# Fewer routing and spline operations, a second layer that runs 16 steps behind, and bias writes ahead of the cell tanh, in a two-layer LSTM and feed-forward kernel

## The chip, the cores and the metric

The kernel runs on one core of one Trainium2 chip. The metric is the device time of one execution in microseconds (us). The kernel before takes 355.48 us, the median of three runs (355.35 to 355.50).

## What is computed

The input x has 16 sequences of 128 time steps, each a vector of 128. Two layers follow one another, and each adds its result to x:

```python
x = x + L0_ffn(L0_lstm(x, h0=cond))      # LSTM, then a routed feed-forward net
x = x + L1_ffn(L1_lstm(x, h0=cond))      # LSTM, then a feed-forward net

# one LSTM step, both layers
preact = x_t @ Wx + b + prev_h @ Wh
next_c = sigmoid(f) * prev_c + sigmoid(i) * tanh(g)
next_h = sigmoid(o) * tanh(next_c)

# L0_ffn: q = routing of a token to one of 64 tiles (8 clusters of 8)
cluster_idx = argmax(calibrate(xf @ cluster_sigs.T))      # first of the largest
local_idx   = argmax(calibrate(tile scores of that cluster))
comp = tanh(gelu(xf @ compress_w1 + b1) @ compress_w2 + b2)
hh   = relu(comp[0] * w1[0] + comp[1] * w1[1] + b1)       # 16 values, rows of the tile
mag  = hh . w2 + b2
y    = layernorm(xf + mag * direction[tile] * output_scale) * gamma + beta

# L1_ffn
s = x @ Win + bin;  h = relu(s[..., None] * W1 + b1);  g = (h * W2).sum() + b2
out = g @ Wout + bout
```

`calibrate` takes a sigmoid of the score, finds the interval between two of eight knots in which it falls, and interpolates.

## The kernel before

Time is cut into 16 chunks of 8 steps. A chunk has 8 x 16 = 128 tokens, one for each partition. The program is a run of 20 rounds. In round r the first layer's LSTM runs its chunk r, its feed-forward net works on chunk r-1, the second layer's LSTM runs 18 steps behind the first (`LAG1 = 2`), and the second net works on chunks r-3 and r-4.

A round is 16 half-steps. Even half-steps belong to the LSTM of the first layer and odd ones to that of the second. Each half-step is the same loop over four engines: PE adds `prev_h @ Wh` to a PSUM bank in 20 small matmuls (L500; 12 with the float16 high part of h, 8 with its low part), ACT takes a tanh of the four gates (L704), DVE mixes (L940) and forms the cell (L947), ACT takes its tanh (L708), DVE writes the high part of h (L953, `h_high`) and h itself (L958, `h_now`), and POOL forms the low part (L394, `h_low`). The two LSTMs are two independent loops that share the four engines, so one can work while the other waits.

All else is fitted into gaps of that pattern by tables of places. A place (h, k) is in half-step h, at point k. On DVE point 0 stands between the mixing and the cell, point 1 between the cell and `h_high`, points 2 and 3 behind `h_now`. On ACT and POOL point 0 stands ahead of the cell tanh or of `h_low`, point 1 behind it. On PE there is one point, behind the 20 matmuls of the half-step. Every engine works strictly in the order of its own list, so an operation that waits holds up everything behind it on its engine. PE's 20 matmuls of half-step h+2 need the `h_high` of half-step h.

What the change touches:

- The routing (`ROUTE_AT`, 23 operations on DVE): one that makes a sigmoid out of ScalarE's tanh, six of `calibrate` for the clusters, four of `first_of_largest`, two that pick the cluster's tile scores, then six and four again. POOL multiplies the two masks out into a one-hot row (L413), PE turns it over (L621), ACT copies it (L749), PE gathers the tile's row (L533).
- The spline and the norm (`SPLINE_AT`, 9 operations on DVE): three for the hidden values, one for `mag2`, one for `y2`, then the statistics. `var_eps` (L1078) is made on DVE, `rstd` (L421) on POOL as a power, `x1_tok` (L1086) on DVE out of `rstd`. PE turns `x1_tok` over (L640) and adds `x1 @ Wx` of the second layer in four float32 parts (L476), as it does for the first layer.
- The second net: PE's product with `win2b` (L527) and with `wout2` (L590) use the same PSUM tile `ps_d`, so L527 waits (`o_ready`) until DVE has read the output of the chunk before out of it (L1103, `o_tok`). POOL adds the constant part of the output ahead of that (L429, `x1_keep`), out of a product made once.
- The bias writes (L699): ACT writes the biases into the next PSUM bank in two halves for each layer, at point 1.

Of the kernel before, what the change touches and what calls it, by code (L numbers as in the profile page):

```python
# [7 lines left out]
ALU = mybir.AluOpType  # L8
ACT = mybir.ActivationFunctionType
# [10 lines left out]
KNOTS = 8  # L20
# [22 lines left out]
LAG1 = 2  # L43
# [80 lines left out]
def build(nc, io, out):  # L124
    with ExitStack() as ctx:
# [22 lines left out]
        ones1 = sb("ones1", [1, TOK])  # L148
# [18 lines left out]
        slopes = sb("slopes", [128, KNOTS])  # L167
        kpos = sb("kpos", [128, KNOTS])
# [66 lines left out]
        x1_tok = sb("x1_tok", [TOK, D])  # L235
        x1_keep = [sb(f"x1_keep{p}", [TOK, D]) for p in range(2)]
# [21 lines left out]
        const_ready = sem("const_ready")  # L258
        pool_step = sem("pool_step")
# [11 lines left out]
        const_ps_ready, ffn1_const_ready = sem("const_ps_ready"), sem("ffn1_const_ready")  # L271
# [18 lines left out]
        x1_ready, x1_kept = sem("x1_ready"), sem("x1_kept")  # L290
# [27 lines left out]
        def _(sp):  # L318
# [4 lines left out]
            sp.dma_start(bias3[:, :], row("L0_ffn_compress_b1").to_broadcast([3, CH])).then_inc(w_bias, 16)  # L323
# [30 lines left out]
            sp.dma_start(kb2[:, :], column("L1_ffn_b2")).then_inc(w_ffn1, 16)  # L354
            sp.dma_start(bout[:, :], row("L1_ffn_bout")).then_inc(w_ffn1, 16)
# [18 lines left out]
        def _(pool):  # L374
# [787 lines left out]
```

## Time and profile before

| | us |
|---|---|
| median of 3 runs | 355.48 |
| the profiled execution's own time | 355.54 |
| its span, first to last instruction | 353.7 |
| PE matmul busy | 294.2 |
| PE weight load busy | 253.7 |
| DVE busy | 284.6 |
| ACT busy | 197.6 |
| POOL busy | 92.5 |

The span leaves out 1.84 us of the execution's time (355.54 less 353.70). Busy times of matmuls include their way through the array, and those of DVE the way through its pipeline, so an engine can start its next operation before the busy time of the last has ended. The engines are at the full clock throughout.

### The profile page before, as it was taken

To read this page: it belongs to the slowest core of one execution; us is meant where nothing else is said; L and a number is where in the kernel's file an instruction comes from. 1 tells how busy PE (TensorE), PEld (TensorE's weight loads), DVE (VectorE), ACT (ScalarE), POOL (GpSimd) and SP (SyncE) were. 2 spreads that over 40 slices of the span, in tenths; PEclk is the share of its full clock that TensorE was granted. 3 is DMA by queue.
4 is the path that set the end of the run, shared out by engine and by line. 5 is a ranking of instruction groups with operands and counts; after the bars stand their busy time and mean duration, and the time that the engine had idled before them with its cause. 6 is when DMAs were issued, how large, how long until landed. Compare 5 with 4: busy or idle time off the path is not lost.

```text
span 353.7 us, 14939 instructions
## 1 busy us (share of the span) xinstructions
PE 294.2 (83%) x5727; PEld 253.7 (72%) x5727; DVE 284.6 (80%) x1834; ACT 197.6 (56%) x859; POOL 92.5 (26%) x369
## 2 busy tenths in 40 slices
PE   5356789999999999999999999999999998766541
PEld 4344577879797878787878878797979786644430
DVE  3478677789888988898898989898988898876353
ACT  3423344566666666565656565666666665644444
POOL 2040214142323223322323231324132323221110
DMA  3310000000000000000000000000000000000000
GB/s 88 88 21 3 9 3 10 2 12 2 4 19 3 17 6 17 2 20 2 19 4 18 2 19 2 18 5 8 12 4 19 9 5 9 2 10 1 9 3 15
DMA packets 8256, 4.58 MB, mean 13 GB/s; under 512 B 2975, under 2 KB 7672, under 8 KB 8184
## 3 DMA queue, kind: packets, MB, share of 16 engines
q1 hardware_dynamic: 8024, 3.36, 3.7%
q8 instruction: 45, 0.74, 0.9%
q10 hardware_dynamic: 160, 0.27, 0.2%
q14 instruction: 27, 0.22, 0.2%
HBM read 2.57 MB, written 1.05 MB: 10 GB/s over the span
## 4 chain that ended last, share of the span: by engine, by line
DVE 44%; PE 26%; ACT 14%; POOL 6%; issue 6%; SPq 2%; DMA 1%; ACTq 0%; DVEq 0%
PE pre L500 17%; DVE mixed L940 8%; DVE gates L947 7%; PE pre L476 5%; ACT cell_tanh L708 5%; DVE h_high L953 5%; ACT gates L704 4%; DVE inner L1046 3%; ACT relus L716 3%; POOL rstd L421 3%; POOL one_hot L413 3%; DVE h_now L958 2%; DVE seg L984 2%; DVE gate_v L992 2%; DVE seg L988 2%
## 5 line engine op out<-in xcount | busy, mean ns | idle before, releaser
L500 PEld LDWEIGHTS pre<-h_high,whb 128*128 128x128 bf16 x3048 | 113.6, 107 | 66.8 <-DVE h_high L953 60.6
L500 PE MATMUL pre<-h_high,whb 128*128 128x16 f16 x3048 | 126.8, 177 | 31.6 <-DVE h_high L953 29.3
L394 POOL TENSOR_TENSOR h_low<-h_now,h_high 128x16 f16<-128x16 f32 x256 | 56.7, 221 | 238.7 <-DVE h_now L958 238.7
L708 ACT ACTIVATE cell_tanh<-gates 128x16 f32<-128x16 f32 x256 | 55.0, 215 | 91.7 <-DVE gates L947 87.8
L500 PE MATMUL pre<-h_low,whb 128*128 128x16 f16 x2032 | 95.6, 176 | 2.9 <-POOL h_low L394 2.9
L476 PE MATMUL pre<-x_t,wx 128*128 128x128 f32 x256 | 95.6, 485 | 1.0 <-ACT wx L674 0.6
L704 ACT ACTIVATE gates<-pre 128x64 f32<-128x64 f32 x256 | 55.1, 215 | 45.5 <-PE pre L500 38.5
L500 PEld LDWEIGHTS pre<-h_low,whb 128*128 128x128 bf16 x2032 | 74.9, 105 | 4.6 <-POOL h_low L394 4.3
L940 DVE SCALAR_TENSOR_TENSOR mixed<-gates 128x48 f32<-128x48 f32 x256 | 53.4, 209 | 26.3 <-ACT gates L704 20.3
L476 PEld LDWEIGHTS pre<-x_t,wx 128*128 128x128 f32 x256 | 63.7, 313 | 1.4 <-issue 0.7
L953 DVE TENSOR_TENSOR h_high<-mixed,cell_tanh 128x16 f16<-128x16 f32 x256 | 46.3, 181 | 19.4 <-ACT cell_tanh L708 14.0
L716 ACT ACTIVATE relus<-s,kb,kw 128x128 f32<-128x128 f32 x128 | 60.8, 482 | 0.0
L947 DVE SCALAR_TENSOR_TENSOR gates<-mixed 128x16 f32<-128x16 f32 x256 | 47.6, 186 | 5.8
L958 DVE TENSOR_TENSOR h_now<-mixed,cell_tanh 128x16 f32<-128x16 f32 x256 | 43.1, 168 | 0.0
L1046 DVE SCALAR_TENSOR_TENSOR inner<-relus,kw,inner 128x128 f32<-128x128 f32 x112 | 39.0, 348 | 1.0
L699 ACT ACTIVATE pre<-bias_q 128x256 f32<-128x256 f32 x62 | 22.7, 368 | 0.0
L590 PE MATMUL ps_d<-wout,inner 128*128 128x128 f32 x32 | 12.1, 483 | 4.5 <-DVE inner L1046 4.5
L621 PE MATMUL ps_b<-identb,one_hot 128*128 128x128 bf16 x16 | 4.2, 265 | 9.1 <-POOL one_hot L413 9.1
L590 PEld LDWEIGHTS ps_d<-wout,inner 128*128 128x128 f32 x32 | 8.1, 313 | 4.8 <-DVE inner L1046 4.8
L421 POOL TENSOR_TENSOR rstd<-var_eps,minus_half 128x1 f32<-128x1 f32 x16 | 9.5, 595 | 7.3 <-DVE var_eps L1078 7.3
L413 POOL TENSOR_TENSOR one_hot<-in_cluster,in_local 128x64 bf16<-128x64 f32 x32 | 8.7, 293 | 5.4 <-DVE in_local L1007 5.2
L621 PEld LDWEIGHTS ps_b<-identb,one_hot 128*128 128x128 bf16 x16 | 1.7, 104 | 10.3 <-issue 10.3
(165 smaller groups left out, 315.1 us busy)
## 6 DMA issues: line engine op xcount, KB each, us to landing
x_tok<-in_x SPq DMA_DIRECT2D x16, 64.0 KB
out_x<-o_tok SPq DMA_DIRECT2D x16, 64.0 KB
wh<-in_L_cond_Wh SPq DMA_DIRECT2D x2, 256.0 KB, 3.2
wx<-in_L_cond_Wx ACTq DMA_DIRECT2D x1, 256.0 KB, 3.9
wx<-in_L_cond_Wx SPq DMA_DIRECT2D x1, 256.0 KB, 4.1
beta<-in_L_ffn_norm_beta SPq DMA_DIRECT2D x1, 64.0 KB, 3.0
gamma<-in_L_ffn_norm_gamma SPq DMA_DIRECT2D x1, 64.0 KB, 3.7
table<-in_L_ffn_directions SPq DMA_DIRECT2D x2, 32.0 KB, 2.3
```

Source lines behind the costliest of these rows:

```text
L394: nc.gpsimd.tensor_tensor(h_low[l][p][:, now], h_now[l][:, :], h_high[l][p][:, now], ALU.subtract).then_inc(part_ready[l][1], 1)
L476: pe.matmul(bank, wx[l][:, g * D:(g + 1) * D], src[:, :], start=False, stop=False, skip_group_check=True)
L500: mm = pe.matmul(pre[l][p][:, q, s], whb[l][:, wp, g * D:(g + 1) * D], h_part_of(l, was, part, before), start=False, stop=True, skip_group ...
L699: nc.scalar.activation(pre[l][p][:, at].rearrange("d q s b -> d q (s b)"), bias_q[:, l, at].unsqueeze(2).to_broadcast([D, 2, TOK]), ACT.Id ...
L704: nc.scalar.activation(gates[l][:, IFO:IFO + 4], pre[l][c.parity][:, :, s], ACT.Tanh).then_inc(gates_ready[l], 1)
L708: nc.scalar.activation(cell_tanh[l][:, :], gates[l][:, CELL], ACT.Tanh, scale=0.5).then_inc(tanh_ready[l], 1)
L716: nc.scalar.activation(relus[:, j, :], s1[:, :], ACT.Relu, bias=kb1[:, j:j + 1], scale=kw1[:, j:j + 1]).then_inc(relus_ready, 1)
L940: nc.vector.scalar_tensor_tensor(out=mixed[l][:, :], in0=gates[l][:, IFO:IFO + 3], scalar=1.0, in1=gates[l][:, OPEN:CELL + 1:4], op0=ALU.a ...
L947: nc.vector.scalar_tensor_tensor(out=gates[l][:, CELL], in0=mixed[l][:, 2], scalar=0.5, in1=mixed[l][:, 1], op0=ALU.mult, op1=ALU.add).the ...
L953: nc.vector.tensor_tensor(h_high[l][c.parity][:, s * B:(s + 1) * B], mixed[l][:, 0], cell_tanh[l][:, :], ALU.mult).then_inc(part_ready[l][ ...
L958: nc.vector.tensor_tensor(h_now[l][:, :], mixed[l][:, 0], cell_tanh[l][:, :], ALU.mult).then_inc(h_ready[l], 1)
L1046: nc.vector.scalar_tensor_tensor(out=inner[:, :], in0=relus[:, j, :], scalar=kw2[:, j:j + 1], in1=inner[:, :], op0=ALU.mult, op1=ALU.add). ...
```

## The change

The routing takes 15 operations on DVE, in these ways: `calibrate` works on ScalarE's tanh directly and sums seven bent lines (away, max with 0 times the bend, sum) in place of interval tests, so three operations stand for six, twice; the sigmoid operation is gone; the two masks `in_cluster` and `in_local` are compared inside the operations that use them; and DVE writes the whole one-hot row of 128 itself. POOL makes a doubled `in_cluster` of 16 columns for that. In the spline, b2 rides as a 17th column and the output scale is multiplied into the table once, so `mag2` is gone. `var_eps` moves from DVE to POOL. The constant part of the second net's output goes into the accumulation: b2 into the first inner sum, `bout` as one more bf16 matmul behind L590. `x1_keep` is gone, and `x1_tok` has four buffers. `LAG1` is 0: the second layer runs 16 steps behind. All tables of places are new.

```diff
-LAG1 = 2
+LAG1 = 0
-ROUTE = 23
+ROUTE = 14
+ONE_HOT = ROUTE
-SPLINE_AT = [(9, 1), (9, 2), (9, 3), (10, 0), (10, 1), (10, 2), (11, 1), (12, 0), (12, 1)]
-AGGREGATE_AT = 11
+SPLINE_AT = [(7, 1), (7, 1), (7, 2), (8, 1), (8, 2), (9, 1), (10, 1)]
+AGGREGATE_AT = 9
-OUT_AT = (4, 1)
+OUT_AT = (2, 2)
-L0_X_AT = [10, 11, 12, 13]
-L1_X_AT = [15, 17, 18, 19]
+L0_X_AT = [5, 8, 9, 10]
+L1_X_AT = [12, 13, 14, 15]
-FFN1_END_AT, TURN_X_AT, FFN1_IN_AT = 4, 5, [6, 7]
-TURN_TILE_AT, GATHER_AT, TURN_X1_AT = 8, 9, 14
+FFN1_END_AT, TURN_X_AT, FFN1_IN_AT = 2, 1, [3, 4]
+TURN_TILE_AT, GATHER_AT, TURN_X1_AT = 6, 7, 11
-BIAS0_AT, BIAS1_AT = [(2, 1), (3, 1)], [(4, 1), (6, 1)]
+BIAS0_AT, BIAS1_AT = [(3, 0), (4, 0)], [(9, 0), (10, 0)]
-TILE_AT, RSTD_AT, KEEP_AT, X_BETA_AT = (7, 0), (11, 0), (8, 1), (10, 1)
+CLUSTER_AT, RSTD_AT, X_BETA_AT = (4, 0), (9, 1), (12, 1)
...
                 if (half, after) == RSTD_AT and c.real:
 
-                    pool.wait_ge(norm_step, c.count(4, 3))
+                    pool.wait_ge(norm_step, c.count(3, 2))
+                    nc.gpsimd.tensor_scalar(var_eps[:, :], mean_var[:, 1:2], 4.0 * EPS_LN, None, ALU.add).then_inc(var_ready, 1)
+                    pool.wait_ge(var_ready, c.count(1, 1))
                     nc.gpsimd.tensor_tensor(rstd[:, :], var_eps[:, :], minus_half[:, :], ALU.pow).then_inc(rstd_ready, 1)
...
                 if half == FFN1_END_AT and c2.real:
 
                     pe.wait_ge(inner_step, c2.count(HALF, HALF))
-                    pe.matmul(ps_d[:, 0:D], inner[:, :], wout2[:, :], start=True, stop=True).then_inc(ffn1_ps_ready, 1)
+                    pe.matmul(ps_d[:, 0:D], inner[:, :], wout2[:, :], start=True, stop=False, skip_group_check=True)
+                    pe.matmul(ps_d[:, 0:D], ones3[:, :], biasb[:, CH:], start=False, stop=True,
+                              skip_group_check=True).then_inc(ffn1_ps_ready, 1)
...
                 if i == 1:
-                    ins = nc.vector.tensor_tensor(seg3, away3, knotwise(slopes), ALU.mult)
+                    ins = nc.vector.scalar_tensor_tensor(out=seg3, in0=away3, scalar=0.0, in1=knotwise(bends),
+                                                         op0=ALU.max, op1=ALU.mult)
                 if i == 2:
-                    ins = nc.vector.tensor_tensor(seg3, seg3, knotwise(knots), ALU.add)
-                if i == 3:
-                    ins = nc.vector.scalar_tensor_tensor(out=seg3, in0=away3, scalar=1.0, in1=seg3, op0=ALU.is_lt, op1=ALU.mult)
-                if i == 4:
-                    ins = nc.vector.scalar_tensor_tensor(out=seg3, in0=away3, scalar=0.0, in1=seg3, op0=ALU.is_ge, op1=ALU.mult)
-                if i == 5:
                     ins = nc.vector.tensor_reduce(gate_v[:, :], seg3, AX_X, ALU.add)
...
+                    nc.vector.scalar_tensor_tensor(out=one_hot[:, :].rearrange("p (c j) -> p c j", c=2 * NC),
+                                                   in0=rank[:, :].unsqueeze(1).to_broadcast([TOK, 2 * NC, TPC]),
+                                                   scalar=rank_m[:, 1:2],
+                                                   in1=in_cluster[:, :].unsqueeze(2).to_broadcast([TOK, 2 * NC, TPC]),
+                                                   op0=ALU.is_equal, op1=ALU.mult).then_inc(one_hot_ready, 1)
...
                 if n == 3:
-                    dve.wait_ge(mag_step, c.count(5, 3))
-                    nc.vector.tensor_scalar(mag2[:, :], mag[:, :], spline[:, C_B2:C_DIR], scale2[:, :],
-                                            ALU.add, ALU.mult).then_inc(mag_step, 1)
```

On POOL, around the power of a middle round. Before, `rstd` stands ahead of the `h_low` of its own half-step 11 (ready0 is the first layer, ready1 the second):

```order
L429 TENSOR_TENSOR x_keep<-x_tok,ffn_const 128x128 [waits x1_ready,o_ready]
L394 TENSOR_TENSOR h_low_1<-h_now,h_high_1 128x16 [waits h_ready1]
L394 TENSOR_TENSOR h_low_1<-h_now,h_high_1 128x16 [waits h_ready0]
L437 TENSOR_TENSOR x_beta<-x_tok,beta 128x128 [waits x1_ready,x_loaded1]
L421 TENSOR_TENSOR rstd<-var_eps,minus_half 128x1 [waits norm_step]
L394 TENSOR_TENSOR h_low_1<-h_now,h_high_1 128x16 [waits h_ready1]
```

Now:

```order
L392 TENSOR_TENSOR h_low_1<-h_now,h_high_1 128x16 [waits h_ready0]
L392 TENSOR_TENSOR h_low_1<-h_now,h_high_1 128x16 [waits h_ready1]
L414 TENSOR_SCALAR var_eps<-mean_var 128x1 [waits norm_step]
L416 TENSOR_TENSOR rstd<-var_eps,minus_half 128x1 [waits var_ready]
L392 TENSOR_TENSOR h_low_1<-h_now,h_high_1 128x16 [waits h_ready0]
L392 TENSOR_TENSOR h_low_1<-h_now,h_high_1 128x16 [waits h_ready1]
```

The power now stands behind the `h_low` of half-step 9, in which the statistics are made, and behind an operation of its own engine that it waits for.

On DVE, the statistics and what is made of them, in the same round of the kernel after (half-steps 9 and 10):

```order
L1104 BN_AGGR mean_var<-stats 128x2
L1058 SCALAR_TENSOR_TENSOR centred<-y,mean_var,gamma 128x128 [waits norm_step]
L939 TENSOR_TENSOR h_high_1<-mixed,cell_tanh 128x16 [waits tanh_ready1]
L944 TENSOR_TENSOR h_now<-mixed,cell_tanh 128x16
L926 SCALAR_TENSOR_TENSOR mixed<-gates 128x48 [waits gates_ready0]
L933 SCALAR_TENSOR_TENSOR gates<-mixed 128x16 [waits mixed_ready0]
L1064 SCALAR_TENSOR_TENSOR x_tok<-centred,rstd,x_beta 128x128 [waits rstd_ready,norm_step]
L939 TENSOR_TENSOR h_high_1<-mixed,cell_tanh 128x16 [waits tanh_ready0]
```

`x1_tok` (x_tok in the row) stands between the cell and the `h_high` of half-step 10; before, it stood so in half-step 12, with the statistics in 11.

On PE, where the second net begins. Before, in half-step 6, two half-steps behind the output it waits for:

```order
L521 MATMUL ps_c<-identh,h_high_1 128x128 [waits mag_step]
L500 MATMUL pre_0<-h_low_0,whb 128x16 [waits part1_ready0]
L500 MATMUL pre_0<-h_low_0,whb 128x16 x7
L527 MATMUL ps_d<-h_high_1,win2b 128x128 [waits o_ready]
L527 MATMUL ps_d<-h_high_1,win2b 128x128 x2
L500 MATMUL pre_0<-h_high_0,whb 128x16 [waits part0_ready1]
```

Now, in half-step 3:

```order
L572 MATMUL ps_d<-wout,inner 128x128 [waits inner_step]
L573 MATMUL ps_d<-biasb,ones 128x128
L487 MATMUL pre_0<-h_high_0,whb 128x16 [waits part0_ready1]
L487 MATMUL pre_0<-h_high_0,whb 128x16 x11
L508 MATMUL ps_c<-identh,h_high_1 128x128 [waits mag_step]
L487 MATMUL pre_0<-h_low_0,whb 128x16 [waits part1_ready1]
L487 MATMUL pre_0<-h_low_0,whb 128x16 x7
L514 MATMUL ps_d<-h_high_1,win2b 128x128 [waits o_ready]
L514 MATMUL ps_d<-h_high_1,win2b 128x128 x2
L487 MATMUL pre_0<-h_high_0,whb 128x16 [waits part0_ready0]
```

The product with `win2b` (L514) now stands between the matmuls of half-steps 3 and 4, with the product that closes the chunk before (L572, L573) one half-step ahead. DVE reads that one out at (2, 2), behind the `h_high` that half-step 4 needs.

## Rows read from the trace of the kernel before

**Rows 1.** The page: busy time of each engine.

```profile
PE 294.2 (83%) x5727; PEld 253.7 (72%) x5727; DVE 284.6 (80%) x1834; ACT 197.6 (56%) x859; POOL 92.5 (26%) x369
```

**Rows 2.** Two stretches: start:end, length, busy PE, PEld, DVE, ACT, POOL.

```profile
46.12:307.85 261.73, 244.99 (x4930) 214.00 (x4930) 230.58 (x1532) 161.46 (x727) 76.82 (x292) 1.00 0.03 9
...
307.85:353.70 45.85, 22.33 (x383) 17.35 (x382) 25.98 (x140) 19.94 (x72) 6.06 (x23) 1.00 0.03 7
```

**Rows 3.** Timeline: start, duration, engine; the round's first table operation, twice.

```profile
158.21 0.31 ACT L736 ACTIVATE tanhs<-ps_a,half_inv_temp 128x72 f32<-128x72 f32 x1
...
176.93 0.31 ACT L736 ACTIVATE tanhs<-ps_a,half_inv_temp 128x72 f32<-128x72 f32 x1
```

**Rows 4.** Timeline: one step of the second layer alone, near the end.

```profile
333.20 0.22 ACT L704 ACTIVATE gates<-pre 128x64 f32<-128x64 f32 x1 [1.06 <-PE pre L500]
333.45 0.21 DVE L940 SCALAR_TENSOR_TENSOR mixed<-gates 128x48 f32<-128x48 f32 x1 [1.02 <-ACT gates L704]
333.70 0.17 DVE L947 SCALAR_TENSOR_TENSOR gates<-mixed 128x16 f32<-128x16 f32 x1
333.90 0.22 ACT L708 ACTIVATE cell_tanh<-gates 128x16 f32<-128x16 f32 x1 [0.48 <-DVE gates L947]
...
334.15 0.18 DVE L953 TENSOR_TENSOR h_high<-mixed,cell_tanh 128x16 f16<-128x16 f32 x1 [0.28 <-ACT cell_tanh L708]
334.24 0.17 DVE L958 TENSOR_TENSOR h_now<-mixed,cell_tanh 128x16 f32<-128x16 f32 x1
334.38 0.40 PEld L500 LDWEIGHTS pre<-h_high,whb 128*128 128x128 bf16 x12 [1.31 <-DVE h_high L953]
...
334.49 0.22 POOL L394 TENSOR_TENSOR h_low<-h_now,h_high 128x16 f16<-128x16 f32 x1 [1.35 <-DVE h_now L958]
...
335.19 0.22 ACT L704 ACTIVATE gates<-pre 128x64 f32<-128x64 f32 x1 [0.30 <-PE pre L500]
```

**Rows 5.** Timeline: gates and bias on ACT, mixing on DVE, with both layers.

```profile
159.24 0.22 ACT L704 ACTIVATE gates<-pre 128x64 f32<-128x64 f32 x1
...
159.62 0.20 DVE L940 SCALAR_TENSOR_TENSOR mixed<-gates 128x48 f32<-128x48 f32 x1
...
161.49 0.37 ACT L699 ACTIVATE pre<-bias_q 128x256 f32<-128x256 f32 x1
...
161.79 0.21 ACT L704 ACTIVATE gates<-pre 128x64 f32<-128x64 f32 x1
```

**Rows 6.** Groups by line: mean ns of one after the comma.

```profile
L986 DVE TENSOR_TENSOR seg<-seg,knots 128x64 f32<-128x64 f32 x32 | 7.2, 224 | 0.1
...
L990 DVE SCALAR_TENSOR_TENSOR seg<-away,seg 128x64 f32<-128x64 f32 x32 | 7.0, 219 | 0.1
...
L1066 DVE TENSOR_SCALAR mag<-mag,spline,scale 128x1 f32<-128x1 f32 x16 | 4.3, 270 | 0.0
```

**Rows 7.** Timeline: from the statistics to `x1_tok`, half-steps 11 and 12.

```profile
170.84 0.17 DVE L1128 BATCH_NORM_AGGREGATE mean_var<-stats 128x2 f32<-128x6 f32 x1
...
171.28 0.60 POOL L421 TENSOR_TENSOR rstd<-var_eps,minus_half 128x1 f32<-128x1 f32 x1 [0.39 <-DVE var_eps L1078]
171.30 0.17 DVE L958 TENSOR_TENSOR h_now<-mixed,cell_tanh 128x16 f32<-128x16 f32 x1
...
171.76 0.17 DVE L947 SCALAR_TENSOR_TENSOR gates<-mixed 128x16 f32<-128x16 f32 x1
171.85 0.21 POOL L394 TENSOR_TENSOR h_low<-h_now,h_high 128x16 f16<-128x16 f32 x1
...
171.99 0.35 DVE L1086 SCALAR_TENSOR_TENSOR x_tok<-centred,rstd,x_beta 128x128 f32<-128x128 f32 x1
```

**Rows 8.** Timeline: the output is read, then PE's product that waits for it.

```profile
344.22 0.18 DVE L953 TENSOR_TENSOR h_high<-mixed,cell_tanh 128x16 f16<-128x16 f32 x1 [0.28 <-ACT cell_tanh L708]
...
344.40 0.28 DVE L1103 TENSOR_TENSOR o_tok<-ps_d,x_keep 128x128 f32<-128x128 f32 x1
...
344.73 0.23 PEld L527 LDWEIGHTS ps_d<-h_high,win2b 128*128 128x128 bf16 x3 [1.17 <-DVE o_tok L1103]
```

More of the change, by code:

```diff
@@ L234, in build @@
         centred = sb("centred", [TOK, D])
-        x1_tok = sb("x1_tok", [TOK, D])
-        x1_keep = [sb(f"x1_keep{p}", [TOK, D]) for p in range(2)]
+        x1_tok = [sb(f"x1_tok{p}", [TOK, D]) for p in range(4)]
         x1_t = sb("x1_t", [D, TOK])
@@ L724, in fill @@
                     prepare_lstm1(half)
-                if here == (4, 0) and r.k is None and r.n == 1:
-                    act.wait_ge(const_ps_ready, 1)
-                    nc.scalar.activation(ffn1_const[:, :], ps_d[:, 0:D], ACT.Identity).then_inc(ffn1_const_ready, 1)
                 if here in BIAS0_AT and (r.k is not None or r.n < CHUNKS - 1):
@@ L917, in set_up @@
                     dve.wait_ge(w_table, 160)
+                    ready()
+                    done(nc.vector.tensor_scalar(table[:, C_DIR:], table[:, C_DIR:], scale2[:, :], None, ALU.mult))
                     ready()
@@ new lines, in route_step @@
+                if n < 3:
+                    calibrate(tanhs[:, 0:NC], c, n)
+                elif n < 6:
+                    first_of_largest(0, n - 3)
+                elif n == 6:
+                    nc.vector.scalar_tensor_tensor(out=sel[:, :].rearrange("p (j c) -> p c j", j=TPC),
+                                                   in0=rank[:, :].unsqueeze(2).to_broadcast([TOK, NC, TPC]),
+                                                   scalar=rank_m[:, 0:1],
+                                                   in1=tanhs[:, NC:].rearrange("p (c j) -> p c j", c=NC),
+                                                   op0=ALU.is_equal, op1=ALU.mult).then_inc(route, 1)
+                elif n == 7:
@@ L1068, in spline_step @@
                 if n == 4:
[L1070 to L1072 removed]
+                    dve.wait_ge(mag_step, c.count(4, 4))
+                    nc.vector.bn_stats(stats[:, :], y2[:, :]).then_inc(norm_step, 1)
                 if n == 5:
[L1074 removed]
@@ L1075, in spline_step @@
[L1075 to L1079 removed]
+                    dve.wait_ge(norm_step, c.count(3, 2))
                     nc.vector.scalar_tensor_tensor(out=centred[:, :], in0=y2[:, :], scalar=mean_var[:, 0:1], in1=gamma[:, :],
@@ L1081, in spline_step @@
                                                    op0=ALU.subtract, op1=ALU.mult).then_inc(norm_step, 1)
-                if n == 8:
-                    dve.wait_ge(norm_step, c.count(4, 4))
+                if n == 6:
+                    dve.wait_ge(norm_step, c.count(3, 3))
                     dve.wait_ge(rstd_ready, c.count(1, 1))
-                    nc.vector.scalar_tensor_tensor(out=x1_tok[:, :], in0=centred[:, :], scalar=rstd[:, :],
+                    nc.vector.scalar_tensor_tensor(out=x1_tok[c.quarter][:, :], in0=centred[:, :], scalar=rstd[:, :],
```

194 lines of the change are left out of this document (80 added, 114 removed).

## The prediction

> **What bounds the kernel now.** I read the engines' shares first, then the stretches, and then the timeline of one round, engine against engine. The page gives PE 83%, weight loads 72%, DVE 80% of the span [rows 1]. In the stretch in which both layers run it is PE 245.0, weight loads 214.0 and DVE 230.6 of 261.73 us, 94, 82 and 88% [rows 2]: no engine is idle for long, and none is full. The timeline shows what sets the pace. The same operation comes at 158.21 and at 176.93, so a round takes 18.72 us [rows 3], and 14 rounds of it (262.1) fill the stretch of 261.73.
>
> A round is eight steps of each LSTM. The step of one layer alone, with nothing in its way, shows its whole loop: gates 333.20, mixing +0.25, cell +0.25, tanh +0.20, `h_high` +0.25, PE +0.23, next gates +0.81, together 1.99 us, and `h_low` starts 0.25 behind `h_now` [rows 4]. Eight of these are 15.92, so each of the two loops loses 18.72 - 15.92 = 2.80 us in a round to work that stands in its way. Two kinds of loss can be seen [rows 5]: the gates begin at 159.24 and their mixing at 159.62, 0.13 later than the 0.25 of the free loop, since DVE was busy; and the gates at 161.79 stand right behind a bias write that began at 161.49 and lasts 0.37. So this kernel is bound by two chains that pass through queues in fixed order, and what a table of places does to `h_high`, PE's 20 matmuls and the mixing is what it is worth.
>
> **The lighter DVE list and the bias writes.** Three operations leave `calibrate` twice: 0.224 (adding the knots), 0.219 (one of the two interval tests) and the other test at about the same, 0.66 each time, 1.3 in both [rows 6]. The sigmoid operation and two masks go as well; each is one more operation of about 0.22 by the same rows, 0.66. The one-hot row comes to DVE, a 128 by 128 operation like the 0.35 of `x1_tok` [rows 7]. `mag2` takes 0.27 off [rows 6] and `var_eps` about 0.15. Together 1.3 + 0.66 - 0.35 + 0.42 = 2.0 us less of DVE in each round. The four bias writes fall into the 0.70 between the gates and the cell tanh [rows 4], in which ACT has room for one of 0.37, so they cost nothing there; if DVE hands the cell over late, they have more room yet. Each of them could cost a loop up to 0.3 where it stood.
>
> How much of it arrives? At the least nothing, if PE's handing over takes its place, and at the most the 2.0 of DVE and some 0.6 of ACT (two bias writes for a loop). I followed one round of the new lists by hand, half-step by half-step, with the steps of rows 4, 0.14 from a small DVE operation to the next independent one and 0.25 to one that depends on it. Outside the two new waits below I get losses of 2.3 us where 2.8 stand now: 0.5 less. The rest stays because the eight float32 x parts, the scores and the closing product still stand between PE's 20 matmuls (four x parts in a row at half-steps 12 to 15 now), and because four half-steps still carry three routing operations. I take -0.5 a round, and keep 0 and -2.6 as ends.
>
> **The first new wait: `x1_tok` for the power on POOL.** Before, the statistics at 170.84 are followed by the power at 171.28, and `x1_tok` stands at 171.99, 1.15 behind the statistics [rows 7]. The power was early, because it stood ahead of `h_low`, which is why `h_low` at 171.85 came 0.55 behind `h_now` at 171.30 instead of 0.25. Now the power stands behind `h_low` of half-step 9. I count from the cell of half-step 9: statistics +0.10, `centred` +0.35, `h_high` +0.62, `h_now` +0.71, `h_low` +0.96 to +1.17, then `var_eps` on POOL. No row has such an operation there; 0.1 to 0.22 (the 0.21 of `h_low` is the nearest row) and 0.05 to 0.2 until POOL sees its own result; I take 0.2 and 0.1. The power then runs from +1.45 to +2.05 (0.60, rows 7) and `x1_tok` begins at +2.15. Its place is between the cell and `h_high` of half-step 10, whose cell is due at +1.10 and whose `h_high` at +1.55. `x1_tok` needs 0.27 before `h_high` can start (171.99 is followed so), so `h_high` comes at +2.42 instead of +1.55: 0.87 late, 0.7 to 1.05 with the ends above. Queued behind it on DVE are that `h_high`, `h_now`, one inner sum, and the mixing of half-step 11, so the other loop is held by about 0.8 too. Both chains pay, and nothing hides it.
>
> **The second new wait: PE for the output.** `ps_d` is one tile. PE's product of half-step 3 with `win2b` has to wait until DVE has read the output of the chunk before, and DVE does this at (2, 2), behind `h_high` and `h_now` of half-step 2. The order is seen at the end of the trace: `h_high` 344.22, `o_tok` 344.40 (+0.18), PE's product 344.73 (+0.51) [rows 8]. Behind it stand PE's 20 matmuls for half-step 4, which need that same `h_high` and would start 0.23 behind it [rows 4]. With the three matmuls of the product (0.23) they start at +0.75. So this loop loses 0.5, and half-step 5 little. At the least 0.2, if half-step 3 on PE is itself that late; I take 0.55 with what it does to half-step 5. Before, two half-steps lay between, and it cost nothing.
>
> The sum for a round is -0.5 + 0.87 + 0.55 = +0.9, 19.6 in place of 18.72, and 14 x 0.9 = +12.6 us.
>
> **The ends of the program.** 128 steps of the first layer and 16 behind them stand where there were 128 and 18: two steps of a layer alone at some 2.02 (333.20 to 335.19 is 1.99 [rows 4]) go, -4.0; two steps that had the first layer alone now have both, 14 full rounds instead of 261.73, +0.4. At the end the work of the last chunk gets later: the last two inner sums of the chunk before stand behind the last step, and with them the closing product and `o_tok`. Before, `o_tok` begins 0.18 behind the last `h_high` [rows 8]. Now an inner sum (0.35), the second one and the product with its extra matmul come first, 1.5 more, and 0.1 for the last chunk's extra matmul: +1.65. The round with the second layer alone swaps one wait for the power for another, 0 within 0.7, and so does the start.
>
> **The sum.** It is made on the span, 353.70, and the execution's own time is 1.84 more. 353.70 + 12.6 - 4.0 + 0.4 + 1.65 = 364.35, and with 1.84 it is 366.2. The profiled execution (355.54) stands 0.06 above the median of 355.48, so 366 for the median, 10.5 more than before. Its own range is 360 to 371.
>
> The Trainium skill, Perfetto Trace Analysis, section Identifying the Most-Contended Engine, says to find the engine with the highest occupancy (for Tensor by weight loads) and to optimize that first. The trace has DVE ahead at 88 to 82% [rows 2], as the rule would have it, and by it taking work off DVE is the right move. It is the last rival below.
>
> The Trainium skill, SBUF — State Buffer, section SBUF: two separate sides, says that GpSimd and a DVE operation with two inputs in SBUF share a port pair and that one blocks the other. `x1_keep` gone would then return up to one such block a round, and `var_eps` on POOL could add one. No row here isolates either, and the sum above has nothing of it.
>
> **Rivals.** First, the new waits don't hold the loops: POOL's two small operations and the power end near the old 1.15, or PE reaches the product of half-step 3 so late that `o_tok` is done. Then 14 x 1.42 = 19.9 goes from the sum: 346, faster than before by 9. For it speaks that both loops already lose 2.8 a round, so some of a wait may fall where they wait anyway; against it that `h_high` is itself behind `x1_tok` in DVE's list. This ends on the other side, and decides once the two waits cost less than 0.65 a round together (0.5 gained, and 0.15 from the ends).
>
> Second, one of the waits counts fully and the other little: 366 - 8 = 358, from 354 to 361.
>
> Third, PE's handing over swallows the relief of DVE: nothing of the 0.5, so +7 and 373. For it speaks PE's 94% [rows 2], against it that it counts time in the array.
>
> Fourth, DVE alone is the bound, as the most occupied engine, and a round shrinks by the whole 2.0 us with the waits hidden: 355.5 - 28 - 2 = 325. Against it: DVE's list has 2.2 us idle a round (12% of 18.72 [rows 2]), and half-steps without routing aren't faster than 1.99.
>
> **Chances.** The forecast 0.58, first rival 0.17, second 0.13, third 0.08, fourth 0.04. The time is the forecast's. The range 348 to 373 leaves out the fourth rival, most of the first and the top of the third. A measurement of this kernel can tell 0.2%, 0.7 us, from no change. Faster: 0.17 + 0.04 + 0.03 of the second, 0.24; within 0.2%: 0.02 of the second; slower: the rest, 0.74.
>
> **What would show it.** A round (from one tanhs to the next) of 19.3 to 19.9 us. On DVE, once a round, `x1_tok` with idle time before it released by the power, 0.7 to 1.0 us, and the power starting some 1.3 us behind the statistics. On PE, idle time before the product with `win2b` released by `o_tok`. Gates no longer start right behind a bias write. From the last tanhs of the routing to the end 43 to 45 us instead of 45.85 [rows 2]. A round under 18.72, or `x1_tok` without idle time before it, would make the prediction wrong.

## The result and the profile after

| | before | after |
|---|---|---|
| median of 4 runs, us | 355.42 | 361.45 (361.43 to 361.47) |
| ratio to before, 95% interval | | 1.017 (1.0152 to 1.0187) |
| span of the profiled execution | 353.7 | 359.6 |

The kernel after is 6.0 us slower. The engines' line of its page, against [rows 1], shows that it is slower with less to do:

```profile
PE 287.1 (80%) x5739; PEld 259.0 (72%) x5739; DVE 270.6 (75%) x1677; ACT 202.5 (56%) x858; POOL 89.8 (25%) x352
```

DVE has 14 us less of busy time than before, in 157 fewer instructions. In the stretch with both layers it is 0.84 us a round (230.58 less 218.76, over 14), not the 2.0 of the prediction: that was a sum of single durations, and neighbours on DVE overlap. The stretches that answer to [rows 2] (start:end, length, then busy PE, PEld, DVE, ACT, POOL):

```profile
47.21:315.42 268.21, 238.67 (x4959) 219.93 (x4958) 218.76 (x1400) 167.32 (x729) 75.03 (x280) 1.00 0.03 9
...
315.42:359.60 44.18, 20.25 (x341) 15.59 (x341) 23.06 (x120) 18.91 (x68) 4.76 (x19) 1.00 0.03 8
```

The start is 47.21 - 46.12 = 1.1 us longer, the stretch with both layers 268.21 - 261.73 = 6.5 longer, the end 45.85 - 44.18 = 1.7 shorter. Together 5.9, the difference of the spans. The round, as in [rows 3], now takes 180.66 - 161.42 = 19.24 us in place of 18.72:

```profile
161.42 0.32 ACT L717 ACTIVATE tanhs<-ps_a,half_inv_temp 128x72 f32<-128x72 f32 x1
...
180.66 0.32 ACT L717 ACTIVATE tanhs<-ps_a,half_inv_temp 128x72 f32<-128x72 f32 x1
```

Where the round lost is told by the list of waits of the kernel after (engine, line and who released it: us in total, times, longest). Before, `x1_tok` waited for the power once, 0.3 us, and the product for the output three times, 2.2 us together:

```profile
DVE x_tok L1064 <- POOL rstd L416: 13.7, 16, 1.3
...
PE ps_b L605 <- DVE one_hot L1015: 10.3, 16, 1.7
...
PE ps_d L514 <- DVE o_tok L1079: 6.8, 14, 0.5
```

The first, 0.86 us in each of 16 chunks, is the wait for the power. The third, 0.49 in each of 14, is PE waiting for the output to be read. (The middle one, for the one-hot row, stood on POOL's L413 before, at 9.1 us, so most of it is no news.) The timeline of a middle round shows the chain of the first, against [rows 7]:

```profile
171.52 0.17 DVE L1104 BATCH_NORM_AGGREGATE mean_var<-stats 128x2 f32<-128x6 f32 x1
...
172.09 0.17 DVE L944 TENSOR_TENSOR h_now<-mixed,cell_tanh 128x16 f32<-128x16 f32 x1
...
172.33 0.21 POOL L392 TENSOR_TENSOR h_low<-h_now,h_high 128x16 f16<-128x16 f32 x1 [0.93 <-DVE h_now L944]
...
172.46 0.18 DVE L933 SCALAR_TENSOR_TENSOR gates<-mixed 128x16 f32<-128x16 f32 x1
172.52 0.22 POOL L414 TENSOR_SCALAR var_eps<-mean_var 128x1 f32<-128x1 f32 x1
172.67 0.22 ACT L692 ACTIVATE cell_tanh<-gates 128x16 f32<-128x16 f32 x1 [0.21 <-DVE gates L933]
...
172.82 0.57 POOL L416 TENSOR_TENSOR rstd<-var_eps,minus_half 128x1 f32<-128x1 f32 x1
173.18 0.20 ACT L688 ACTIVATE gates<-pre 128x64 f32<-128x64 f32 x1
173.50 0.35 DVE L1064 SCALAR_TENSOR_TENSOR x_tok<-centred,rstd,x_beta 128x128 f32<-128x128 f32 x1 [0.86 <-POOL rstd L416]
173.77 0.17 DVE L939 TENSOR_TENSOR h_high<-mixed,cell_tanh 128x16 f16<-128x16 f32 x1
...
174.20 0.20 DVE L926 SCALAR_TENSOR_TENSOR mixed<-gates 128x48 f32<-128x48 f32 x1
```

The power starts 1.30 behind the statistics (0.44 before). `x1_tok` has its place behind the cell that began at 172.46, and starts at 173.50. The `h_high` of the first layer follows at 173.77; 0.25 behind its tanh [rows 4] it would have been 172.92, so it is 0.85 late. The second layer's mixing, whose gates began at 173.18, begins 1.02 behind them instead of 0.25. One wait on DVE holds both loops. And the second wait, against [rows 8]:

```profile
182.90 0.18 DVE L939 TENSOR_TENSOR h_high<-mixed,cell_tanh 128x16 f16<-128x16 f32 x1
...
183.07 0.28 DVE L1079 TENSOR_TENSOR o_tok<-ps_d,x_tok 128x128 f32<-128x128 f32 x1
...
183.41 0.50 PE L514 MATMUL ps_d<-h_high,win2b 128*128 128x128 f16 x3 [0.52 <-DVE o_tok L1079]
```

The product starts 0.51 behind `h_high`, and behind it stand the 20 matmuls of the next half-step, the first 12 of which need nothing but `h_high`.

### The profile page after: what moved, and what is told of

It reads as the page before. It is cut to its first block, busy times and chain, and to the rows that moved or that the text cites. A ratio compares the mean times of both kernels' runs of the same rounds, so it can differ in the third digit from the quotient of the medians.

```text
span 359.6 us, 14773 instructions
## 1 busy us (share of the span) xinstructions
PE 287.1 (80%) x5739; PEld 259.0 (72%) x5739; DVE 270.6 (75%) x1677; ACT 202.5 (56%) x858; POOL 89.8 (25%) x352
## 4 chain that ended last, share of the span: by engine, by line
DVE 43%; PE 33%; ACT 8%; issue 6%; POOL 4%; SPq 2%; DMA 1%; DVEq 0%; ACTq 0%
PE pre L487 17%; PE pre L463 10%; DVE mixed L926 6%; DVE gates L933 6%; DVE h_high L939 5%; DVE h_now L944 4%; ACT gates L688 3%; DVE inner L1030 3%; POOL rstd L416 3%; ACT cell_tanh L692 2%; PE ps_b L624 2%; PE ps_d L514 2%; DVE gate_v L972 2%; DVE x_tok L1064 2%; DVE ranks L981 2%
## 5 line engine op out<-in xcount | busy, mean ns | idle before, releaser
L487 PEld LDWEIGHTS pre<-h_high,whb 128*128 128x128 bf16 x3048 | 124.2, 109 | 44.3 <-DVE h_high L939 36.0
L487 PE MATMUL pre<-h_high,whb 128*128 128x16 f16 x3048 | 129.0, 177 | 23.6 <-DVE h_high L939 23.1
L392 POOL TENSOR_TENSOR h_low<-h_now,h_high 128x16 f16<-128x16 f32 x256 | 61.0, 238 | 256.7 <-DVE h_now L944 256.7
L487 PEld LDWEIGHTS pre<-h_low,whb 128*128 128x128 bf16 x2032 | 76.1, 105 | 0.5
L939 DVE TENSOR_TENSOR h_high<-mixed,cell_tanh 128x16 f16<-128x16 f32 x256 | 44.3, 173 | 20.2 <-ACT cell_tanh L692 18.5
L624 PE MATMUL ps_b<-ident,x_tok 128*128 128x128 f32 x16 | 7.6, 476 | 13.5 <-DVE x_tok L1064 13.5
L572 PE MATMUL ps_d<-wout,inner 128*128 128x128 f32 x32 | 12.5, 494 | 6.6 <-DVE inner L1030 6.6
L1064 DVE SCALAR_TENSOR_TENSOR x_tok<-centred,rstd,x_beta 128x128 f32<-128x128 f32 x16 | 5.6, 352 | 13.7 <-POOL rstd L416 13.7
L738 ACT ACTIVATE x_t<-ps_b 128x128 f32<-128x128 f32 x16 | 4.4, 277 | 16.8 <-PE ps_b L624 16.8
L624 PEld LDWEIGHTS ps_b<-ident,x_tok 128*128 128x128 f32 x16 | 2.9, 183 | 15.2 <-DVE x_tok L1064 15.2
L514 PE MATMUL ps_d<-h_high,win2b 128*128 128x128 f16 x48 | 8.0, 304 | 6.8 <-DVE o_tok L1079 6.8
```

The source lines that it names most:

```text
L392: nc.gpsimd.tensor_tensor(h_low[l][p][:, now], h_now[l][:, :], h_high[l][p][:, now], ALU.subtract).then_inc(part_ready[l][1], 1)
L487: mm = pe.matmul(pre[l][p][:, q, s], whb[l][:, wp, g * D:(g + 1) * D], h_part_of(l, was, part, before), start=False, stop=True, skip_group ...
L939: nc.vector.tensor_tensor(h_high[l][c.parity][:, s * B:(s + 1) * B], mixed[l][:, 0], cell_tanh[l][:, :], ALU.mult).then_inc(part_ready[l][ ...
```

## The experiments

Each run was timed beside the kernel before on one chip, which was not the same chip for all. Differences to the kernel after are therefore taken through the differences to the kernel before, which took 355.35 to 355.70 in these runs and 355.42 beside the kernel after. The length of a round is read from each trace between two of the routing's tanhs, in the middle of the program.

**The two waits moved away, one by one and together.** For `x1_later`, the norm's end one half-step later:

```diff
-SPLINE_AT = [(7, 1), (7, 1), (7, 2), (8, 1), (8, 2), (9, 1), (10, 1)]
+SPLINE_AT = [(7, 1), (7, 1), (7, 2), (8, 1), (8, 2), (9, 1), (11, 1)]
-INNER_AT = [(10, 2), (11, 1), (12, 2), (13, 1), (14, 1), (15, 1), (16, 1), (16, 2)]
+INNER_AT = [(10, 1), (11, 2), (12, 2), (13, 1), (14, 1), (15, 1), (16, 1), (16, 2)]
-L1_X_AT = [12, 13, 14, 15]
+L1_X_AT = [13, 14, 15, 16]
-TURN_TILE_AT, GATHER_AT, TURN_X1_AT = 6, 7, 11
+TURN_TILE_AT, GATHER_AT, TURN_X1_AT = 6, 7, 12
-H_TOK_AT, TILE_T_AT, SPLINE_ROW_AT, X1_T_AT = (5, 1), (6, 0), (7, 0), (11, 0)
+H_TOK_AT, TILE_T_AT, SPLINE_ROW_AT, X1_T_AT = (5, 1), (6, 0), (7, 0), (12, 0)
-RELU_AT = [(8, 0), (10, 1), (12, 0), (12, 1), (13, 0), (14, 0), (15, 0), (16, 0)]
+RELU_AT = [(8, 0), (10, 1), (11, 0), (12, 1), (13, 0), (14, 0), (15, 0), (16, 0)]
```

> The kernel after with x1_tok one half-step later, at (11, 1), and with what follows from it: its transposition at 12, the second layer's x parts at 13 to 16, the first two inner sums at (10, 1) and (11, 2). Theory A (the wait of DVE for POOL's power holds both loops): x1_tok finds the power done, 0.85 us a round goes, of which 0.1 to 0.3 comes back because an x part and the scores now stand in one half-step; 361.4 - 14 x 0.65 = 352, from 349 to 355, and a round of 18.4 to 18.7. Theory B (the loops would wait there anyway, for PE's x parts): the idle time moves to other places and the time stays at 361, from 359 to 363.

Measured: 355.38, ratio 1.0 (0.999 to 1.0009), 6.0 below the kernel after, a round of 18.87. That is neither theory's number (A ended at 355, B began at 359): the wait for the power is gone from the list, 0.85, and only 0.37 a round arrived. What took the rest is what the expectation named and took too small. The timeline of this kernel around half-step 0:

```profile
157.79 0.22 PEld L502 LDWEIGHTS ps_a<-score_wb,h_high 128*128 128x128 f16 x3
157.81 0.18 DVE L939 TENSOR_TENSOR h_high<-mixed,cell_tanh 128x16 f16<-128x16 f32 x1
...
158.15 0.55 PEld L463 LDWEIGHTS pre<-x_t,wx 128*128 128x128 f32 x2
...
158.57 0.15 PEld L487 LDWEIGHTS pre<-h_high,whb 128*128 128x128 bf16 x1
```

`h_high` comes at 157.81 and would be used at 158.04; the scores and behind them the x part of half-step 16 hold PE until 158.57, 0.53 a round.

`ffn_later` moves PE's product away from the output it waits for:

```diff
-FFN1_END_AT, TURN_X_AT, FFN1_IN_AT = 2, 1, [3, 4]
+FFN1_END_AT, TURN_X_AT, FFN1_IN_AT = 2, 1, [4, 5]
-TANHS_AT, GELU_AT, X_T_AT, S1_AT = (1, 0), (1, 1), (2, 0), (5, 0)
+TANHS_AT, GELU_AT, X_T_AT, S1_AT = (1, 0), (1, 1), (2, 0), (6, 1)
```

> The kernel after with the second net's first product at half-steps 4 and 5 in place of 3 and 4, and its copy (s1) at (6, 1). Theory A (PE's wait for o_tok delays the 20 matmuls of half-step 4 and with them the first layer's loop): 0.5 us a round goes, 361.4 - 7 = 354.5, from 353 to 357. Theory B (the other loop, or the wait for the power, sets the pace, so a loop that is early waits later): 361, from 360 to 362.5.

Measured: 357.88, ratio 1.0072 (1.0057 to 1.0087), 3.5 below the kernel after, a round of 18.94. This lies in neither range and is half of what theory A had. The local wait was 0.49 and 0.30 a round came back. Counted from the round's tanhs, the gates of half-step 4 come 0.60 earlier than in the kernel after, those of half-step 5 0.21, of half-step 6 0.09, and from half-step 7 on 0.30: the rest goes where the product now stands, ahead of the x part of half-step 5.

> Both edits of x1_later and ffn_later together. Theory A (the two waits add up, as in the prediction's sum): 361.4 minus 7 minus 9 = 345, from 341 to 349, a round of 17.9 to 18.2, which is below the kernel before (355.4). Theory B (PE handing over, or DVE, takes over as soon as one wait is gone): no better than the better of the two alone, 351 or more.

Measured: 351.79, ratio 0.9901 (0.9886 to 0.9916), 9.6 below the kernel after, a round of 18.57. The two add up (6.0 + 3.5), as theory A had it, but at their measured size and not at the expected one (A's range ended at 349). The number lies in theory B's range, 351 or more, but B's condition fails: 351.8 is 3.6 better than the better of the two, where B allowed no more than the better one.

**A dose on the power.** It is made twice, the first time for nobody:

```diff
+        spare = sb("spare", [TOK, 1])
...
-                    pool.wait_ge(var_ready, c.count(1, 1))
+                    pool.wait_ge(var_ready, c.count(2, 1))
+                    nc.gpsimd.tensor_tensor(spare[:, :], var_eps[:, :], minus_half[:, :], ALU.pow).then_inc(var_ready, 1)
                     nc.gpsimd.tensor_tensor(rstd[:, :], var_eps[:, :], minus_half[:, :], ALU.pow).then_inc(rstd_ready, 1)
```

> The kernel after with the power on POOL made twice, one behind the other (the first into a tile that nobody reads): a dose of 0.6 us on the disputed wait, in each of 16 chunks. Theory A (the wait for the power is on the path of both loops, whole): 361.4 + 16 x 0.6 = 371, from 369.5 to 372, and the idle time of x1_tok grows from 0.85 to 1.45. Theory B (only part of that wait reaches the loops, as the 0.36 a round that moving x1_tok gave back might say): 0.2 to 0.4 us a round, 365 to 368.

Measured: 369.99, ratio 1.0402 (1.0386 to 1.0417), 8.3 above the kernel after. The list of waits of this kernel has, in place of 13.7:

```profile
DVE x_tok L1066 <- POOL rstd L418: 22.3, 16, 1.8
```

So 8.6 us more of waiting and 8.3 us more of time. Theory A stands: what is added to this wait goes almost wholly into the time. The dose was 0.54 a chunk in the list and not 0.6.

**The power ahead of the low part.** One number of the tables is changed:

```diff
-CLUSTER_AT, RSTD_AT, X_BETA_AT = (4, 0), (9, 1), (12, 1)
+CLUSTER_AT, RSTD_AT, X_BETA_AT = (4, 0), (9, 0), (12, 1)
```

> The kernel after with var_eps and the power at (9, 0), ahead of the low part of half-step 9, as the kernel before has them ahead of that of half-step 11. x1_tok then finds the power done within 0.2 us, and h_low of half-step 9 comes 0.2 to 0.4 later. Theory A (what x1_later lost again is the x part beside the scores in half-step 0, not the wait itself): 0.5 to 0.7 us a round goes, 352 to 354.5. Theory B (whatever comes in place of the wait costs half of it, since the two loops are then held by PE): as x1_later, 355.4 or more.

Measured: 353.53, ratio 0.9939 (0.9922 to 0.9956), 8.2 below the kernel after and below the kernel before, a round of 18.71. Theory A. With one table entry of POOL the change turns from slower to faster. The timeline of this kernel shows what is left:

```profile
168.70 0.38 POOL L414 TENSOR_SCALAR var_eps<-mean_var 128x1 f32<-128x1 f32 x1 [0.39 <-DVE mean_var L1104]
169.16 0.61 POOL L416 TENSOR_TENSOR rstd<-var_eps,minus_half 128x1 f32<-128x1 f32 x1
169.75 0.21 POOL L392 TENSOR_TENSOR h_low<-h_now,h_high 128x16 f16<-128x16 f32 x1
...
169.88 0.35 DVE L1064 SCALAR_TENSOR_TENSOR x_tok<-centred,rstd,x_beta 128x128 f32<-128x128 f32 x1 [0.33 <-POOL rstd L416]
```

The power starts 0.46 behind `var_eps`, `x1_tok` still waits 0.33, and `h_low` now stands behind the power, 0.75 behind the `h_now` of 169.00 that it needs.

**Both remedies.** `pow_ahead` and `ffn_later` together.

> pow_ahead and ffn_later together, the candidate for the fastest. The two moves of the last runs added up to 0.02 us (6.07 and 3.57 gave 9.66), so theory A: pow_ahead's time less 3.6, 348.5 to 351. Theory B (a third wait, PE for the one-hot row, holds the other loop now): less than 2 us below pow_ahead.

Measured: 349.88, ratio 0.9836 (0.9821 to 0.9851), 11.8 below the kernel after, a round of 18.40. The parts gave 8.2 and 3.5, 11.7 together. Theory A; the wait for the one-hot row, still in its list, did not take over.

**And `var_eps` back on DVE**, on top of that:

```diff
                 if n == 5:
                     dve.wait_ge(norm_step, c.count(3, 2))
+                    nc.vector.tensor_scalar(var_eps[:, :], mean_var[:, 1:2], 4.0 * EPS_LN, None, ALU.add).then_inc(var_ready, 1)
...
-                    pool.wait_ge(norm_step, c.count(3, 2))
-                    nc.gpsimd.tensor_scalar(var_eps[:, :], mean_var[:, 1:2], 4.0 * EPS_LN, None, ALU.add).then_inc(var_ready, 1)
```

> ahead_ffn (349.88) with var_eps on DVE again, ahead of centred, so that POOL has the power alone. In pow_ahead's trace var_eps takes POOL 0.38 us, the power starts 0.46 behind it, and x1_tok still waits 0.33. Theory A (POOL's chain is on the path): x1_tok waits no more, h_low of half-step 9 comes 0.3 earlier, 0.2 to 0.4 us a round, 344.5 to 347. Theory B (centred and h_high of half-step 9 come 0.15 to 0.25 later instead, which takes it back): 349.2 to 350.5.

Measured: 345.53, ratio 0.9715 (0.9698 to 0.9731), a round of 18.13. Theory A, and the fastest of all: 10.2 us below the kernel before, and 16.2 below the kernel after, whose operations it has, in other places and with `var_eps` on another engine. The gain over `ahead_ffn` reaches both loops: `h_low` starts 0.39 behind its `h_now` in place of 0.74, and the gates of half-step 11, which need it, come 0.31 earlier in the round; those of half-step 12, whose `h_high` stands behind `x1_tok`, come 0.30 earlier. Its list of waits has the power once, in one chunk:

```profile
DVE x_tok L1063 <- POOL rstd L414: 0.4, 1, 0.4
```

**The lighter DVE list and the bias writes, alone in the kernel before.**

```diff
-BIAS0_AT, BIAS1_AT = [(2, 1), (3, 1)], [(4, 1), (6, 1)]
+BIAS0_AT, BIAS1_AT = [(2, 0), (3, 0)], [(4, 0), (6, 0)]
```

> The kernel before with nothing changed but the bias writes at point 0 in place of point 1, in the same half-steps (2, 3, 4 and 6). Theory A (a bias write behind the cell tanh delays the gates of the next half-step, and ahead of it nothing): 0.2 to 0.3 us a round goes, 355.4 - 3.5 = 352, from 350.5 to 353.5. Theory B (what the gates lose there, DVE's full list in these half-steps takes anyway): 355.4, within 0.7.

Measured: 352.68, ratio 0.9928 (0.9913 to 0.9942), 2.7 below the kernel before, a round of 18.51 to 18.52. Theory A at its lower end: 0.2 a round from the bias writes alone. Around the gates of half-step 4, against [rows 5], no bias write stands between the cell tanh and the gates:

```profile
161.16 0.22 ACT L708 ACTIVATE cell_tanh<-gates 128x16 f32<-128x16 f32 x1 [0.55 <-DVE gates L947]
161.29 0.20 ACT L704 ACTIVATE gates<-pre 128x64 f32<-128x64 f32 x1
```

`before_short` leaves out the middle of `calibrate` (so its routing picks other tiles), and its list of places is shortened to match:

```diff
-ROUTE = 23
+ROUTE = 17
...
-                if i == 2:
-                    ins = nc.vector.tensor_tensor(seg3, seg3, knotwise(knots), ALU.add)
-                if i == 3:
-                    ins = nc.vector.scalar_tensor_tensor(out=seg3, in0=away3, scalar=1.0, in1=seg3, op0=ALU.is_lt, op1=ALU.mult)
-                if i == 4:
-                    ins = nc.vector.scalar_tensor_tensor(out=seg3, in0=away3, scalar=0.0, in1=seg3, op0=ALU.is_ge, op1=ALU.mult)
-                if i == 5:
+                if i == 2:
                     ins = nc.vector.tensor_reduce(gate_v[:, :], seg3, AX_X, ALU.add)
```

> The kernel before with three of the six calibrate operations left out, both times (the knots are not added, and the two interval tests are not made, so the routing picks other tiles), all else in its place. This is DVE's relief alone: 1.3 us less busy time a round. Theory A (about a quarter of what leaves DVE's list reaches the loops, as the prediction took it): 0.2 to 0.5 us a round, 348.5 to 352.5. Theory B (the half-steps of the routing, 2 to 5, are held by PE's x parts and the bias writes, and nothing arrives): 355.4, within 0.7. Theory C (DVE is the bound): 1.3 us a round, 337.

Measured: 353.52, ratio 0.9939 (0.9924 to 0.9954), 2.1 below. Most rounds take 18.58, two of the middle ones 18.72. Six operations of 0.22 left each round and 0.15 a round arrived, a little under theory A's range, far from theory C. Its trace suggests a reason, which the next run tests: in half-steps 3 and 4 the gates come right behind a bias write, as in this piece of its timeline.

```profile
159.36 0.22 ACT L708 ACTIVATE cell_tanh<-gates 128x16 f32<-128x16 f32 x1 [0.75 <-DVE gates L947]
159.48 0.37 ACT L699 ACTIVATE pre<-bias_q 128x256 f32<-128x256 f32 x1
159.79 0.20 ACT L704 ACTIVATE gates<-pre 128x64 f32<-128x64 f32 x1
```

> before_short and before_bias together: the kernel before with three calibrate operations left out both times (the routing picks other tiles) and the bias writes ahead of the cell tanh. Alone they gave 2.15 and 2.67 us. Theory A (in before_short the gates of half-steps 2 to 5 came right behind the bias writes on ACT, which took what DVE gave): together they give clearly more than 4.8, 6 to 10 us, 346 to 349.5 where before is 355.5, and a round of 18.0 to 18.3. Theory B (the two are independent): 4.8, 350.7. Theory C (PE's x parts hold these half-steps either way): 3 or less, 352.5.

Measured: 351.98, ratio 0.9898 (0.9881 to 0.9914), 3.6 below the kernel before, most rounds 18.47. That is less than the sum of 4.8, between theories B and C; theory A fell, and with it the reason above. With both obstacles gone, the gates of half-steps 1 to 4 in its trace come 1.14 to 1.15 us apart:

```profile
157.85 0.22 ACT L704 ACTIVATE gates<-pre 128x64 f32<-128x64 f32 x1
...
158.79 0.50 PEld L476 LDWEIGHTS pre<-x_t,wx 128*128 128x128 f32 x2
...
159.00 0.22 ACT L704 ACTIVATE gates<-pre 128x64 f32<-128x64 f32 x1
159.05 0.18 DVE L953 TENSOR_TENSOR h_high<-mixed,cell_tanh 128x16 f16<-128x16 f32 x1
...
159.28 0.52 PEld L500 LDWEIGHTS pre<-h_high,whb 128*128 128x128 bf16 x12
```

The x part (L476) is followed 0.49 later by the 20 matmuls of the next half-step, without idle time. But they also begin 0.23 behind their `h_high` of 159.05, which is the distance of the free loop [rows 4]. So PE's list is full here, and an earlier `h_high` would find the x part in its way; the one that comes now finds nothing. That PE sets 1.15 a half-step where it has 20 matmuls and an x part, and that what DVE and ACT give back beyond that is lost, is argued from this full list and not shown: no run takes an x part away.

**The bias writes back behind the tanh, in the kernel after.**

```diff
-BIAS0_AT, BIAS1_AT = [(3, 0), (4, 0)], [(9, 0), (10, 0)]
+BIAS0_AT, BIAS1_AT = [(3, 1), (4, 1)], [(9, 1), (10, 1)]
```

> The kernel after with the bias writes at point 1 (behind the cell tanh) again, in its own half-steps 3, 4, 9 and 10. Theory A (what the kernel before gained from point 0, 2.7 us, is a property of the place): 363.5 to 365. Theory B (in half-steps 9 to 11 the loops are held by the wait for the power and in 3 and 4 by the wait for o_tok, so a bias write behind the tanh is covered there): 361.4 to 362.5.

Measured: 368.26, ratio 1.0356 (1.034 to 1.0371), 6.5 above the kernel after. Both theories missed, and the list of waits of this kernel shows what neither had (the kernel after has 1.4 us for the same pair):

```profile
PE pre L463 <- ACT pre L683: 10.9, 15, 1.8
```

The first x part of half-step 5 has to wait for the bias of its bank, which at (4, 1) is written too late: 0.7 us a round of a new wait on PE, of which 0.4 a round reaches the time. So this run doesn't price the place on ACT alone; it shows that here the place also decides when an x part may begin.

## Why the prediction was right, and where its sizes were off

**The direction and the two mechanisms: right.** The forecast was 366 with its own range of 360 to 371, slower, and the measured 361.45 lies in it, but the change is 6.0 us where 10.5 was forecast. Being inside that range is in part luck: with start and end as predicted, the measured stretch would have given 359.7. The round of 19.24 is also just under the 19.3 to 19.9 that the prediction named. The prediction named two new waits from the order of the lists alone, and both are in the trace, at the named places, the first with 0.86 of idle time where 0.7 to 1.0 was named and with the power 1.30 behind the statistics where 1.3 was. The test of the first is direct: removing it on POOL's side (`pow_ahead`) takes 8.2 us away, making the power twice (`pow_twice`) adds 8.3.

**The wait for the power: right, step by step until the round.** Predicted from the cell: `h_now` +0.71, power +1.45, `x1_tok` +2.15. Measured from the cell at 171.43: `h_now` +0.66, `var_eps` 0.22 as the nearest row had it, power +1.39, `x1_tok` +2.07. The delay of `h_high` was 0.85, with 0.87 in the sum. What removing it gave is 0.53 a round with the power ahead and another 0.27 with `var_eps` gone from POOL, 0.80 in all.

**The wait for the output: right place, oversized.** The product starts 0.51 behind `h_high` as [rows 8] said, and the local wait is 0.49. But the term was 0.55 a round and `ffn_later` gave 0.30. The sum priced the wait where it stands and not where its work would stand without it. This is the term that was most off: 0.25 a round, 3.5 us.

**The relief: about right, for partly wrong reasons.** With both waits taken out the new lists run at 18.13 (`eps_on_dve`), 0.59 below 18.72; the term was 0.5. Inside it, the bias writes are worth 0.2 in the lists of before and the shorter `calibrate` 0.15 alone, 0.26 the two together. The rest, some 0.3, is in no run by itself; the other removed operations and the new places are what is left for it. `-0.59 + 0.80 + 0.30 = +0.51` is the round's 0.52, but this is no test of its own: the 0.59 is what `eps_on_dve` leaves when the steps to it are taken off.

**14 rounds: oversized.** The sum took the whole difference for each of 14 rounds. The first two rounds with both layers have no second net yet, so no wait for the output; they took 18.60 and 18.58, where they took 18.40 and 18.69 before, and nearly all others took 19.2 to 19.3. The stretch grew by 6.5, not by 12.6 + 0.4. Most of that gap is the round (0.52 and not 0.9).

**The ends.** The end was predicted 2.35 shorter on the shift and the last chunk (-4.0 + 1.65) and came out 1.67 shorter. The timeline of the last step, against [rows 8], shows the term that was said at 1.5:

```profile
348.19 0.18 DVE L939 TENSOR_TENSOR h_high<-mixed,cell_tanh 128x16 f16<-128x16 f32 x1
...
349.22 0.50 PEld L572 LDWEIGHTS ps_d<-wout,inner 128*128 128x128 f32 x2 [2.12 <-DVE inner L1030]
...
350.16 0.29 DVE L1079 TENSOR_TENSOR o_tok<-ps_d,x_tok 128x128 f32<-128x128 f32 x1 [0.99 <-PE ps_d L573]
```

`o_tok` begins 1.97 behind the last `h_high` in place of 0.18, 1.79. The start was taken as unchanged and grew by 1.1, which was a miss. Half of it is there at the second step, whose gates come at 13.09 instead of 12.55. PE turns the signatures over at 11.76 instead of 11.51, when the load of gamma that it waits for has landed, and then turns the x tile, which the new table puts ahead of the second step's matmuls. No run tries either by itself, and the other half was not followed.

```profile
11.76 0.36 PE L558 MATMUL ps_d<-ident,raw 64*128 64x64 f32 x1 [2.24 <-DMA gamma<-in_L_ffn_norm_gamma]
12.05 0.18 PEld L584 LDWEIGHTS ps_b<-ident,x_tok 128*128 128x128 f32 x1
...
13.09 0.22 ACT L688 ACTIVATE gates<-pre 128x64 f32<-128x64 f32 x1 [2.61 <-PE pre L487]
```

**The rivals.** The first, waits that are covered, is out by the dose. The second, one wait whole and the other little, is near the truth: the power's wait counted for 0.80 of 0.87 and the output's for 0.30 of 0.55, and its range of 354 to 361 ends just under the measured time. The third, PE swallowing DVE's relief, may hold in the half-steps with x parts (1.15 apart) and does not hold for the round: the lists still got 0.59 faster. The fourth, DVE as the bound, is out: six operations of 0.22 gave 0.15 a round. The Trainium skill, Perfetto Trace Analysis, section Identifying the Most-Contended Engine, would have the engine with the highest occupancy optimized first. Here DVE was that engine and 14 us of its busy time went. The lists without the two waits did get 0.59 a round faster, so the trace does not speak against this; but the kernel as it was changed got slower, since what its two new waits cost was decided by chains through the queues of four engines and not by their shares.

Another piece of the prediction that missed is the bias writes' price: it had them cost nothing at point 0 and up to 0.3 at point 1, and did not see that an x part waits for them (`bias_back`).

## What to carry to other kernels

In a kernel of interleaved serial loops, price a new table of places by following the operation that is waited for through its queue: what stands ahead of it there, when that may start, and which loop's next link stands behind the waiter. An operation moved to a helper engine to relieve a busy one can cost more than it saves, by what waits for it and by what waits behind it in the helper's list; `var_eps` on POOL saved DVE 0.15 us and cost 0.27 a round (`ahead_ffn` against `eps_on_dve`), through `x1_tok` and through `h_low`. And a wait that is removed gives back only what its work does not cost at the new place: here 0.30 of 0.49, and 0.37 of 0.85 in one case, where the scores stood next to it.

## What the runs showed of the hardware

Operations of DVE and POOL can stretch one another. In the fastest kernel a cell operation takes 0.31 us beside POOL's `x_beta` and 0.17 one half-step on, when `x_beta` is done:

```profile
151.13 0.45 POOL L422 TENSOR_TENSOR x_beta<-x_tok,beta 128x128 f32<-128x128 f32 x1
151.31 0.31 DVE L931 SCALAR_TENSOR_TENSOR gates<-mixed 128x16 f32<-128x16 f32 x1
...
152.42 0.17 DVE L931 SCALAR_TENSOR_TENSOR gates<-mixed 128x16 f32<-128x16 f32 x1
```

The largest case is in the start of the kernel after, where DVE's `sig_a` (128x64, at 18.73) takes 1.15 beside a POOL operation of 1.15 (`wh`, 128x512) that began 0.06 earlier; in the kernel before, where it began 0.01 ahead of that one, it took 0.20.

It goes the other way too: `var_eps` took POOL 0.22 in a middle round of the kernel after and 0.38 in `pow_ahead`, where it runs beside DVE's `centred`. The Trainium skill, SBUF — State Buffer, section SBUF: two separate sides, has the two engines share a port pair that one of them holds for a whole instruction; the cell ended when `x_beta` did, at 151.6, which agrees. Of this the prediction's sum had nothing. That the stretched `var_eps` is part of why moving it off POOL gave more than 0.22 is likely, and no run shows it alone.
